# Another order in the tail of a gated cross-attention and FFN kernel: second scores of the last sequence behind an FFN tile, down products placed between the steps of the last sequences

## The diff under test

Only the list in `tail()` changes, with one more name of a PSUM bank for a down product. `S2` and both `Exp` of the last sequence stand right behind the last FFN tile of the group before; the turn of the normalised first half and its rounding stand behind `AttnLow` of sequence 2. `Mix` of the last sequence stands between the down products 0 and 1 of the group before, its `Turn4` behind product 1. Down product 2 of that group stands between FFN tiles 5 and 6 of the first half, product 3 behind `Turn3` of the second half, product 0 of the last group behind `LowRank`, and its product 1 between tiles 3 and 4 of the second half. No work is added or removed.

```diff
@@ -178,28 +178,28 @@
     return [(-1, "Keep", 1),
             (0, "Turn4", 2), (0, "Norm4", 2),
             (-1, "Up", 7), (-1, "Relu", 7), (-1, "Square", 7),
-            (0, "Turn3", 0), (0, "NtHigh", 0), (-1, "SqLow", 6),
-            (0, "Turn2", 2), (0, "AttnHigh", 2), (0, "AttnLow", 2), (0, "NtLow", 0),
-            (0, "S2", 3), (-1, "SqLow", 7),
+            (0, "S2", 3), (0, "Exp", 3, 0), (0, "Exp", 3, 1), (-1, "SqLow", 6),
+            (0, "Turn2", 2), (0, "AttnHigh", 2), (0, "AttnLow", 2), (0, "Turn3", 0), (0, "NtHigh", 0), (0, "NtLow", 0),
+            (-1, "SqLow", 7),
             (0, "Out", 2), (0, "OutSum", 2),
-            (0, "LowRank", 0), (0, "LowHigh", 0), (0, "LowLow", 0), (0, "Exp", 3, 0), (0, "Exp", 3, 1),
-            (-1, "Down", 0), (-1, "Gain", 0), (-1, "Sum", 0),
+            (0, "LowRank", 0), (0, "LowHigh", 0), (0, "LowLow", 0),
+            *down(-1, 0, "f0"),
+            (0, "Mix", 3, 0), (0, "Mix", 3, 1), (0, "Evict", 3),
             *down(-1, 1, "x"), (-1, "Store", 0),
-            *ups(0, 0),
-            (0, "Mix", 3, 0), (0, "Mix", 3, 1), (0, "Evict", 3),
-            *ups(0, 1, 2),
             (0, "Turn4", 3), (0, "Norm4", 3),
-            *ups(0, 3, 4),
+            *ups(0, 0, 1),
             (0, "Turn2", 3), (0, "AttnHigh", 3), (0, "AttnLow", 3),
-            *ups(0, 5, 6),
+            *ups(0, 2, 3),
             (0, "Out", 3), (0, "OutSum", 3), (0, "Stats2", 1), (0, "Rstd2", 1),
-            *ups(0, 7),
-            *down(-1, 2, "score"), (0, "SqLow", 7, 0), *down(-1, 3, "score"), (-1, "Store", 1), (0, "Norm2", 1), (0, "Keep", 0),
-            (0, "Turn3", 1), (0, "NtHigh", 1), (0, "NtLow", 1),
-            (0, "Down", 0, "score"),
-            (0, "LowRank", 1), (0, "LowHigh", 1), (0, "LowLow", 1), (0, "Gain", 0, "score"), (0, "Sum", 0),
+            *ups(0, 4, 5), *down(-1, 2, "score"),
+            *ups(0, 6, 7), (0, "Norm2", 1), (0, "SqLow", 7, 0),
+            (0, "Turn3", 1), (0, "NtHigh", 1), (0, "Keep", 0),
+            (-1, "Down", 3, "score"), (0, "NtLow", 1), (-1, "Gain", 3, "score"), (-1, "Sum", 3), (-1, "Store", 1),
+            (0, "LowRank", 1), (0, "LowHigh", 1),
+            (0, "Down", 0, "score"), (0, "LowLow", 1), (0, "Gain", 0, "score"), (0, "Sum", 0),
+            *ups(1, 0, 1, 2, 3),
             *down(0, 1, "score"), (0, "Store", 0),
-            *ups(1, *range(HC)), (0, "SqLow", HC - 1, 1), (0, "Keep", 1),
+            *ups(1, 4, 5, 6, 7), (0, "SqLow", 7, 1), (0, "Keep", 1),
             *down(0, 2, "score"), *down(0, 3, "score"), (0, "Store", 1)]
 
 
@@ -368,6 +368,8 @@
         def down_bank(b, bank):
             if bank == "score":
                 return bank_score[:, b, 0:D]
+            if bank == "f0":
+                return bank_f[:, 0, 0:D]
             return bank_x[:, 0:D] if bank == "x" else bank_f[:, b % 2, 0:D]
 
         mask_row = kept[0:GROUPS, 0:2, :].rearrange("p b n -> p (b n)")
```

## The computation

```python
def attention(value, key, query, mask, Wq, bq, Wk, bk, Wv, bv, Wo, bo):
    q, k, v = heads(query @ Wq + bq), heads(key @ Wk + bk), heads(value @ Wv + bv)   # 16 heads of depth 16
    logits = einsum('bhqd,bhkd->bhqk', q, k) / sqrt(16)
    logits = where(mask, logits, -inf)
    return merge(softmax(logits) @ v) @ Wo + bo

def bitlinear(x, w):
    scale = clip(mean(abs(w), axis=1, keepdims=True), 1e-5, None)
    tern = clip(round(w / scale), -1, 1)
    return x @ (tern * scale).T

def ffn(x, fast_b, w_fc, w_proj, u, v, gate):            # 256 -> 1024 -> 256, rank 16
    h = bitlinear(x, w_fc) + gate * (x @ v.T @ fast_b.T @ u.T)
    r = maximum(h, 0)
    return bitlinear(r * r, w_proj)

x = x + tanh(g_xattn) * attention(ctx, ctx, layernorm(x), mask, ...)
x = x + tanh(g_ffn) * ffn(layernorm(x), ...)
```

## Where the time went without the edit

| | |
|---|---|
| time, median of 3 runs (lowest to highest) | 469.06 us (468.54 to 470.87) |
| the profiled execution: its time, its span | 470.53 us, 468.7 us |
| PE busy | 427.0 us, 91% of the span |
| DVE busy | 292.4 us, 62% |
| ACT busy | 252.2 us, 54% |
| POOL busy | 189.9 us, 41% |
| mean granted PE clock | 0.96 of full speed |

### One profiled run, no edit

The page is one execution under the profiler, slowest core; times in us unless marked ns, Lnnn a source line. Parts: engine busy times, 40 slices in busy tenths (PEclk is TensorE's granted clock), DMA queues, the critical chain, the costliest instruction groups (busy, mean ns, idle before and its releaser), DMA issues.

```text
span 468.7 us, 13099 instructions
## 1 busy us (share of the span) xinstructions
PE 427.0 (91%) x4950; PEld 354.6 (76%) x4950; DVE 292.4 (62%) x620; ACT 252.2 (54%) x408; POOL 189.9 (41%) x208
## 2 busy tenths in 40 slices
PE   2588897879999999999999999999999999798986
PEld 2386686657888778987788788878897778677885
DVE  7554669626865677556964695568755564555544
ACT  3235532536854676457735675467645771477724
POOL 6113911513624353525425353334351443235544
PEclk9859777989999999999999999999999999999999
DMA  6681111141103410151115110331112101300010
GB/s 198 167 276 42 52 24 25 25 130 32 50 13 103 111 32 25 40 169 36 36 27 160 42 45 14 101 110 27 24 44 79 37 31 37 84 2 2 24 40 29
DMA packets 31386, 29.85 MB, mean 64 GB/s; under 512 B 6108, under 2 KB 28756, under 8 KB 31340
## 3 DMA queue, kind: packets, MB, share of 16 engines
q1 hardware_dynamic: 31084, 28.70, 21.9%
q10 hardware_dynamic: 256, 0.52, 0.4%
HBM read 16.34 MB, written 4.21 MB: 44 GB/s over the span
## 4 chain that ended last, share of the span: by engine, by line
PE 73%; issue 10%; DVE 6%; ACT 6%; POOL 2%; DMA 1%; ACTq 0%; SPq 0%; POOLq 0%; DVEq 0%
PE bank_f L783 12%; PE bank_x L654 8%; PE bank_mix L719 7%; PE bank_score L683 7%; PE bank_score L703 6%; PE bank_f L810 5%; PE bank_f L811 5%; PE bank_mix L591 5%; PE bank_x L591 3%; PE bank_mix L726 3%; PE bank_f L786 3%; ACT relu L931 2%; PE bank_f L591 2%; PE bank_mix L732 1%; DMA c_in<-in_ctx_t 1%
## 5 line engine op out<-in xcount | busy, mean ns | idle before, releaser
L1060 DVE TENSOR_REDUCE maxima<-bank_score 128x8 f32<-128x1024 f32 x64 | 78.0, 1220 | 50.6 <-PE bank_score L683 50.6
L1189 POOL TENSOR_TENSOR square<-relu 128x512 f32<-128x512 f32 (+1 forms) x72 | 74.9, 1043 | 83.5 <-ACT relu L931 80.8
L889 ACT ACTIVATE probs<-bank_score 128x1024 f32<-128x1024 f32 x64 | 62.0, 1020 | 17.9 <-PE bank_score L703 17.9
L931 ACT ACTIVATE relu<-bank_f,fc_scale 128x512 f32<-128x512 f32 (+1 forms) x72 | 45.5, 632 | 31.7 <-PE bank_f L786 31.7
L1117 DVE TENSOR_TENSOR sq_lo<-square,sq_hi 128x512 fp32r<-128x512 f32 (+1 forms) x72 | 46.0, 651 | 22.6 <-POOL square L1189 22.5
L1195 POOL TENSOR_TENSOR kept<-y,kept 128x256 f32<-128x256 f32 x32 | 23.7, 740 | 88.6 <-DVE y L1123 88.5
L810 PE MATMUL bank_f<-pj_tern,sq_hi 128*128 128x256 f32 x200 | 50.5, 291 | 0.0
L811 PE MATMUL bank_f<-pj_tern,sq_lo 128*128 128x256 f32 x200 | 48.5, 281 | 0.0
L683 PE MATMUL bank_score<-k_stack,q_stack 17*128 17x128 f32 x1024 | 40.1, 295 | 9.0 <-DMA q_stack<-qk 5.7
L683 PEld LDWEIGHTS bank_score<-k_stack,q_stack 17*128 17x128 f32 x1024 | 33.8, 196 | 17.0 <-issue 9.1
L783 PE MATMUL bank_f<-nt_hi,fc_tern 128*128 128x512 f32 (+1 forms) x144 | 46.4, 403 | 0.0
(11 more groups left out here) (160 smaller groups left out, 872.6 us busy)
## 6 DMA issues: line engine op xcount, KB each, us to landing
x_in<-in_x SPq DMA_DIRECT2D x8, 512.0 KB, 3.9
c_in<-in_ctx_t SPq DMA_DIRECT2D x8, 512.0 KB, 4.7
res<-in_x SPq DMA_DIRECT2D x16, 256.0 KB, 2.8
out_x<-kept SPq DMA_DIRECT2D x16, 256.0 KB, 2.3
q_stack<-qk SPq DMA_DIRECT2D x112, 32.0 KB, 2.0
k_stack<-qk SPq DMA_DIRECT2D x112, 32.0 KB
q_stack<-max_rows SPq DMA_DIRECT2D x128, 2.0 KB
fc_in<-in_w_fc_t SPq DMA_DIRECT2D x1, 1024.0 KB, 5.4
```

What stands on the lines that cost most here:

```text
L889: act.activation(probs[:, 8 * t:8 * (t + 1), :].rearrange("p h t -> p (h t)"), bank_score[:, 2 * t:2 * t + 2, :].rearrange("p r n -> p (r ...
L931: act.activation(relu[:, u % 2, cols], bank_f[:, u % 2, 0:cols.stop - cols.start], ACT.Relu, scale=fc_scale[:, u:u + 1]).then_inc(relu_mad ...
L1060: dve.tensor_reduce(maxima[:, b, 0:HEADS].rearrange("p (j r) -> p r j", r=QUARTERS)[:, 2 * t:2 * t + 2, :], bank_score[:, 2 * t:2 * t + 2, ...
L1189: pool.tensor_tensor(square[:, u % 2, cols], relu[:, u % 2, cols], relu[:, u % 2, cols], ALU.mult).then_inc(square_made, 1)
```

## Measured

New time over old: 1.0145, so slower.

The changed kernel takes 475.15 us (median of 5 runs, 473.82 to 479.65) where the kernel before takes 469.25 us (5 runs, 468.54 to 470.87). The ratio is 1.0145, with a 95% interval of 1.0104 to 1.0186: slower, by 5.9 us by the medians and 6.8 us by the ratio.

What follows compares the result with a forecast made beforehand. The prediction took PE, almost without a gap behind 425 us, to bound the end: +1.4 + 0.6 - 0.8, less about 0.5 us of small waits, put at about +0.7 us; forecast 469.6 us, range 468.2 to 471.1 us.

Steps and rivals of the forecast that it cites:

- the end moves by the change in PE's idle time alone: Behind 425 us PE runs almost without a gap and the work is the same, so only PE's idle time counts.
- The first wait: PE between sequence 2's turns and output projection: attention's rounding on ACT comes 1.4 to 1.5 us later, about 1.4 us lost.
- The second wait: PE waiting for the second half's normalising on DVE: about 2.2 us where it was 1.6 us, so 0.6 us more lost.
- The gains: A down product amid the second half's eight tiles lets ACT catch up, about 0.8 us gained; small waits give about 0.5 us.
- small waits in the first half: Waits among the first half's tiles, which two down products now relieve: about 0.5 us less.
- The forecast's way to the other side: Late output projection delays sum and mix, tiles regain nothing: 2.5 us later, 471.6 us; slower by over 0.5% had chance 0.09.

## Looking back

### Why the prediction was wrong

**The main cause.** The forecast was 469.6 us, in a range of 468.2 to 471.1 us, no change that matters; it became 475.15 us, ratio 1.0145. The new order opens two long pauses of PE, 2.64 us and 3.45 us, and behind each of them PE worked for some microseconds at half its clock. In the traces the tail, counted from the first product of the last 512-column tile to the last gain, grew from 39.06 to 45.66 us, by 6.60 us: 3.94 us of that is work at half rate and 2.66 us is the order itself. With PE kept busy in both pauses by useless products, and the order and the waits untouched, the clock stayed at 1.00, the tail took 41.72 us, and the kernel took 471.73 us, ratio 1.006 (1.0028 to 1.0091).

**The step that failed most: the end moves by the change in PE's idle time alone.** The forecast took a product to cost the same 0.12 us wherever it stands. Behind the first pause it took 0.21 us, at a granted clock of 0.50 from 429.8 to 435.3 us, and again from 452.4 to 455.8 us. The term was missing from the sum altogether, and it was larger than all the others. The profile before couldn't show it in the tail, where the longest pause, 1.57 us, was followed by a clock of 1.00. Its first 100 us did show it, and they were not read. Behind a pause of 5.66 us that ended at 22.89 us, PE worked at 0.50 until about 32 us, and behind one of 1.56 us, ended at 77.57 us, until 84 us. PE's row behind that second pause and the two stretches, in the kernel before:

```profile
77.57 0.69 PE L732 MATMUL bank_mix<-ident,attn 128*128 128x128 f32 x2 [1.56 <-DVE attn L1070]
```

```profile
22.90:32.00 9.10, 8.58 (x63) 7.84 (x63) 5.46 (x8) 2.18 (x4) 0.00 (x0) 0.50 0.88 316
77.50:84.00 6.50, 6.43 (x51) 5.75 (x51) 4.42 (x9) 2.32 (x3) 0.00 (x0) 0.50 0.00 0
```

So the length of a pause alone doesn't tell what follows: behind 1.57 us in the tail PE worked at 1.00, and behind 1.56 us here, with a wait of 0.78 us shortly ahead of it (ended at 75.36 us), at 0.50.

The Trainium skill, "TensorE: Matmul & The Clock Gate", Part 1: The HAM clock gate, says that the clock is either half or full, set by how busy PE has been; the trace agrees, with 0.50 and 1.00 and nothing else in stretches that hold no switch. The same page of the Trainium skill, HAM oscillation, prices a throttled stretch at half its length: an estimate from it is (5.5 + 3.4) / 2 = 4.5 us, and the measured price was 3.94 us, which decides.

**The first wait was sized right.** Two exponentials (1.92 us) ahead of the attention's rounding on ACT were to cost about 1.4 us at the output projection. It started 5.97 us after the tail's first product where it had been 4.62 us: 1.35 us. The pause itself grew by more, from 0.77 to 2.64 us, mostly because a wait of 0.47 us shortly ahead of it was gone. With both exponentials put behind the rounding of the first half the kernel took 470.63 us (ratio 1.0033), as the pause fell to 0.8 us and its half-rate stretch went.

**The second wait was sized too small.** It was forecast at 2.2 us and was 3.45 us. The forecast counted tile 6's own relu, square and low part, but not what stood ahead of them in the queues of POOL and DVE. The normalising stood on DVE behind the low part of tile 6, whose square stood on POOL behind the sum of down product 2, and the gain before that sum had waited on DVE behind the low part of tile 4. So the normalising began at 450.17 us although its inputs were there at 446.1 us. This chain is read from the trace; no run moved the sum or the gain alone. With the normalising ahead of both low parts the wait was 1.52 us, no half-rate stretch followed, and the kernel took 471.84 us (ratio 1.0055).

**The gains came, but smaller.** A down product among the tiles of the second half was to give back 0.8 us, small waits in the first half 0.5 us. In the trace with the pauses filled the clock plays no part. There the time from output projection to turn is 18.74 us against 18.85 us before. But a down product of 1.87 us had been moved out of it, so it is 1.76 us dearer: 1.88 us more wait at the turn, less 0.12 us of small waits. The forecast had 0.6 less 0.5 us for it. The time from turn to last gain is 17.02 us against 15.59 us, with that down product of 1.87 us moved in: a gain of 0.44 us. So the order alone, with 1.34 us up to the output projection (5.96 against 4.62 us in the same trace), makes 1.34 + 1.76 - 0.44 = 2.66 us and not 0.7 us. (From the 469.06 us before, 0.7 us would have given 469.8 us, not the 469.6 us forecast.) The forecast's way to the other side, nothing regained in the tiles of the second half and 471.6 us, comes near the 471.73 us measured with the pauses filled, but by luck: those tiles did regain something, and the second wait made the rest.

**What the list is worth without its two pauses.** With both moves together no half-rate stretch was left and the kernel took 469.14 us, ratio 1.0004 (0.998 to 1.0028): the rest of the new order neither gains nor costs time that can be told here, though in its one trace the tail is 0.77 us shorter than before (38.29 against 39.06 us). The two moves alone gave back 3.23 and 4.01 us of the tail in their profiled executions, together 7.37 us. That these nearly add up is partly luck, since the pause that each left in place cost 1.04 us more in the one and 0.90 us less in the other than in the changed kernel.

**What stays open.** The price of one pause varies. The same 3.45 us pause was followed by a loss of 1.5 us in one profiled execution and 2.5 us in another. The same 2.64 us pause cost 2.4 us in the changed kernel and 1.5 us where only the normalising was moved (18.35 us from output projection to turn, against 16.82 us with both moves). Why equal pauses cost unequal times stays open, and the split of 3.94 and 2.66 us holds for these executions. The timed ratios (1.0145 against 1.006) put the clock's share at about 4.0 us, but the interval of each ratio is 1.5 to 1.9 us to either side.

### What to carry to other kernels

An idle microsecond on PE isn't only lost: where a reordering makes a pause longer than any that the stage had at full clock, read the granted clock behind it and add the work that would run at half rate. Before the change is run, look through the profile before, in all its stages, for pauses that were followed by less than full clock. To tell waits from clock, fill the pause with useless products and leave the order alone; what comes back is the clock's share. And when work is put into a gap, follow the queues of all engines that serve it, since its gain and sum may land ahead of something that the next step waits for.

### What the runs showed of the hardware

The clock need not fall inside the pause that brings it down. Behind a 2.64 us pause it had fallen before the pause ended in one execution (0.75 over the pause, 0.50 behind it); in another, where only the normalising had been moved and the pause was as long, it was still 1.00 in the microsecond in which work began again and 0.50 two microseconds later. Behind a 3.45 us pause it stayed at 1.00 for 1.4 us of full work and then fell to 0.50 for 3.4 us. So the slow work can begin well after the wait that caused it, and a wait list alone doesn't show the cost. Nor does the length of a wait tell it: pauses of 1.52 and 1.57 us in the tail were followed by 1.00, and one of 1.56 us at 77.57 us in the kernel before by 0.50 until 84 us; at 50 us in the same trace the clock fell to 0.50 though no wait of PE since 42 us was longer than 0.79 us. With useless products in both pauses, PE busy for 2.17 of 2.9 us and for 2.83 of 3.6 us, the granted clock stood at 1.00 in them and behind them.
